# Decoder layer on one core: self-attention scores as 64x64 blocks instead of 128x128 tiles

## Chip, cores and metric

The kernel runs on one core of one Trainium2 chip. Its time is device microseconds of one launch. A core has five engines that run their own instruction streams and meet at semaphores: TensorE (PE, matmuls and transposes into the eight PSUM banks), VectorE (DVE), ScalarE (ACT), GpSimd (POOL) and SyncE (SP, which issues the DMAs here).

## What is computed

One pre-norm decoder layer in float32 on x of 16 sequences x 64 tokens x 256 features:

```python
x = x + attn(layernorm(x), w_qkv, w_out)          # 16 heads of 128, rotary, causal
x = x + xattn(layernorm(x), ctx_512, ctx_512, ...) # 16 query heads, 4 key heads of 16
x = x + ffn(layernorm(x), A, B, Wr, br)            # best of 8 low-rank experts per token
```

The change is in `attn`. For each sequence and head:

```python
scores = einsum('bhid,bhjd->bhij', q, k) * scale
scores = where(causal, scores, -inf)
out = einsum('bhij,bhjd->bhid', softmax(scores, -1), v)
```

Tokens of different sequences never meet, and a sequence has 64 tokens.

## The kernel before

The 1024 tokens are 8 tiles of 128, so a tile holds two sequences. Tiles 0 to 3 are chunk 0, tiles 4 to 7 chunk 1 (`CT` = 4 tiles, `CN` = 512 tokens). The 16 heads are taken in 8 pairs, one pair per iteration; an iteration has four units u = 0 to 3, each one chunk (u // 2) and one head of the pair (u % 2), 32 units in all. Iteration 0 ("first") also prepares weights of later stages, iterations 1 to 6 are a hardware loop, iteration 7 ("end") and a short "last" one drain the pipeline. Cross-attention and the experts follow.

The work of a unit is spread over three units of time, and each engine's order is written out by hand in its `iteration` function. TensorE runs in unit u: `project_qk` (L784, query and key, 12 matmuls of 512 columns, the operands split in a high and a low part), `scores` of unit u-1 (L795), `transpose_probs` of unit u-2 (L804), then the value projection (L829, odd u) or the output projection of the pair before (L845, even u), then `attend` of unit u-2 (L815).

`scores` multiplies, for each tile t of the chunk, all 128 queries by all 128 keys into 128 columns of bank BS. Half of each 128x128 result belongs to pairs of tokens of different sequences. `mask_and_max` on VectorE adds a 128x128 mask (zero only where the sequence agrees and the key is not later) to all 512 columns (L1165) and takes the row maximum (L1168). ScalarE's `exponentials` (L632) runs four exponentials of 128 columns, each with its row sum; VectorE takes reciprocals (L1175); GpSimd's `normalise` multiplies (L482). `transpose_probs` transposes four 128x128 blocks into bank BT_, ScalarE's `copy_probsT` (L641) copies all 512 columns to `probsT`, and `attend` multiplies each tile's values (128 tokens) by its `probsT`. Entries between sequences are zero there.

The other lines that matter: ScalarE's `swap` (L623, L624) exchanges the halves of the projections, VectorE's `rope` (L1155 cosine, L1157 sine) and GpSimd's `rope_add` (L474) finish the rotary embedding; `ao_high` (ScalarE, L653) and `ao_low` (VectorE, L1188) split the attention output; `add_out` (VectorE, L1182) adds the output projection to x. On GpSimd, `lo_qk`, `lo_v` and `lo_o` (L444 to L452) make the low parts of the weights, and the memset of `vblk` (L455) runs before the first rotary sum. SP loads the constants (L381, L386) at the start, and weights one iteration ahead.

In the cross-attention stage, L926 adds a mask by a full-width matmul in one pass (bf16, 512 columns), L929 are scores whose stationary operand has 64 columns, with the two sequences of a tile in the two halves of the output partitions, L1026 are four transposes, and L1052 are products with 32-column stationary operands and 64 moving columns. A float32 matmul shows as two records in the trace, a float32 transpose as one.

Of the kernel before, what the change touches and what calls it, by code (L numbers as in the profile page):

```python
# [7 lines left out]
ALU = mybir.AluOpType  # L8
ACT = mybir.ActivationFunctionType
# [27 lines left out]

_COLS = {}
_at = 0
for _name, _n in (("ident", P), ("mask", P), ("xmask", S), ("cosq", S), ("sinq", S), ("cosk", S), ("sink", S),  # L40
                  ("xcosq", XD), ("xsinq", XD), ("xcosk", XD), ("xsink", XD), ("first", E)):
    _COLS[_name] = (_at, _at + _n)
    _at += _n
# [12 lines left out]
def constants():  # L56

    c = np.zeros((P, CONST_N), np.float32)

    def put(name, a):  # L60
        lo, hi = _COLS[name]
        c[:, lo:hi] = a

    put("ident", np.eye(P))
    p, j = np.arange(P)[:, None], np.arange(P)[None, :]
    put("mask", np.where((p // S == j // S) & (j <= p), 0.0, NEG))
    put("xmask", np.where(np.arange(S)[None, :] <= p % S, 0.0, NEG))
    cos, sin = rope_tables(S, HD)
    scale = np.float32(HD) ** np.float32(-0.5)
    put("cosq", cos.T * scale)  # L70
    put("sinq", sin.T * scale)
    put("cosk", cos.T)
    put("sink", sin.T)
    cos, sin = rope_tables(S, XD)
    cos, sin = np.tile(cos, (2, 1)), np.tile(sin, (2, 1))
    scale = np.float32(XD) ** np.float32(-0.5)
    put("xcosq", cos * scale)
    put("xsinq", sin * scale)
    put("xcosk", cos)
    put("xsink", sin)  # L80
    put("first", np.arange(E, 0, -1)[None, :])
    return c


def decoder_kernel(nc, x, ctx_in, w_qkv, w_o, q_norm_w, k_norm_w, wx_o, ffn_a, ffn_b, ffn_wr, ffn_br, consts, out):
# [6 lines left out]
    with ExitStack() as stack:  # L92
# [3 lines left out]
        def sem(name):  # L96
            return stack.enter_context(nc.semaphore(name))
# [37 lines left out]
        def sbm(name, shape, dt=F32):  # L135
            return main_mem.enter_context(nc.sbuf_tensor(name, shape, dt))
# [12 lines left out]
        cos_t = [sbm(f"cos_t{i}", [P, CN]) for i in range(2)]  # L149
        sin_t = [sbm(f"sin_t{i}", [P, CN]) for i in range(2)]  # L150
        qk = [[sbm(f"qk{h}{i}", [P, CN]) for i in range(2)] for h in range(2)]
        masked = [sbm(f"masked{h}", [P, CT, P]) for h in range(2)]
        nmax = [sbm(f"nmax{h}", [P, CT]) for h in range(2)]
        expd = [sbm(f"expd{h}", [P, CT, P]) for h in range(2)]
        rsum = [sbm(f"rsum{h}", [P, CT]) for h in range(2)]
        rrec = [sbm(f"rrec{h}", [P, CT]) for h in range(2)]
        probs = [sbm(f"probs{h}", [P, CT, P]) for h in range(2)]
        probsT = sbm("probsT", [P, CT, P])
        vals = [sbm(f"vals{c}", [P, CT, 2 * HD]) for c in range(2)]
        with ExitStack() as early:  # L160
# [62 lines left out]
        small_loaded = sem("small_loaded")  # L223
        ab_loaded = sem("ab_loaded")
        vblk_zeroed = sem("vblk_zeroed")
        ctx_loaded = sem("ctx_loaded")
        kblk_loaded = sem("kblk_loaded")
        out_stored = sem("out_stored")
# [200 lines left out]
        def _(pool):  # L429
# [22 lines left out]
                pool.tensor_tensor(wo_lo[:, :, :], wo_st[:, :, :], wo_hi[:, :, :].bitcast(F32), ALU.subtract).then_inc(wo_lo_done, 1)  # L452

            lo_qk(0, 0)
            pool.memset(vblk[:, :, :, :], 0.0).then_inc(vblk_zeroed, 1)  # L455

            def prepare_cross(u):
# [18 lines left out]
            def normalise(it, u):  # L476

                h, n = (u - 1) % 2, it * 4 + u - 1
                pool.wait_ge(recip_done, n + 1)
                if needed(n - 1):  # L480
                    pool.wait_ge(probsT_ps_done, n - 1)
                pool.tensor_tensor(probs[h][:, :, :], expd[h][:, :, :],  # L482
                                   rrec[h][:, :].unsqueeze(2).to_broadcast([P, CT, P]), ALU.mult).then_inc(probs_done, 1)

            def iteration(it, mode):
                for u in range(4):
# [89 lines left out]
        def _(act):  # L576
# [59 lines left out]
            def copy_probsT(it, u):  # L636
                n = it * 4 + u - 2
                act.wait_ge(probsT_ps_done, n + 1)
                if needed(n):
                    act.wait_ge(av_done, n)  # L640
                act.activation(probsT[:, :, :], BT_[:, :].rearrange("p (t n) -> p t n", t=CT), ACT.Copy).then_inc(probsT_done, 1)  # L641

            def copy_v(it, c):
                act.wait_ge(v_done, it * 2 + c + 1)
# [113 lines left out]
        def _(pe):  # L758
# [29 lines left out]
            def scores(it, u):  # L788
                h, n = (u - 1) % 2, it * 4 + u - 1
                pe.wait_ge(qk_roped[1], n + 1)  # L790
                if needed(n):
                    pe.wait_ge(mask_done, n)
                for t in range(CT):
                    cols = slice(t * P, (t + 1) * P)
                    mm = pe.matmul(BS[:, cols], qk[h][0][:, cols], qk[h][1][:, cols], start=True, stop=True)  # L795
                mm.then_inc(scores_done, 1)

            def transpose_probs(it, u):
                h, n = u % 2, it * 4 + u - 2
                pe.wait_ge(probs_done, n + 1)  # L800
                if needed(n):
                    pe.wait_ge(probsT_done, n)
                for t in range(CT):
                    mm = pe.transpose(BT_[:, t * P:(t + 1) * P], probs[h][:, t, :], ident)  # L804
                mm.then_inc(probsT_ps_done, 1)

            def attend(it, u):
# [268 lines left out]
        def _(dve):  # L1076
# [83 lines left out]
            def mask_and_max(it, u):  # L1160
                h, n = (u - 1) % 2, it * 4 + u - 1
                dve.wait_ge(scores_done, n + 1)
                if needed(n - 1):
                    dve.wait_ge(exp_done, n - 1)
                dve.tensor_tensor(masked[h][:, :, :], BS[:, :].rearrange("p (t n) -> p t n", t=CT),  # L1165
                                  C("mask").unsqueeze(1).to_broadcast([P, CT, P]), ALU.add).then_inc(mask_done, 1)
                dve.wait_ge(mask_done, n + 1)
                dve.tensor_reduce(nmax[h][:, :], masked[h][:, :, :], AX_X, ALU.max, negate=True).then_inc(max_done, 1)  # L1168

# [240 lines left out]
```

## Time and profile before

| what | us |
|---|---|
| median of 3 runs | 371.28 |
| lowest and highest of them | 369.28, 372.46 |
| span of the profiled execution (first to last instruction) | 370.6 |
| TensorE busy in it | 342.1 (92%) |
| VectorE busy | 270.1 (73%) |
| ScalarE busy | 248.7 (67%) |
| GpSimd busy | 216.9 (59%) |

The three runs are times of whole launches; the profile is one further execution, of which only the span is known, so what lies around the span can only be taken from the comparison with the median. Busy time of an engine is the time in which it has an instruction running; matmuls are pipelined, so records overlap and the mean duration of one is longer than its share of the busy time. The chain that ended last is followed back from the last instruction; a piece on it is work that nothing else covered.

### The profile page before, as it was taken

How to read it: one execution, taken by the hardware profiler on the slowest of the kernel's cores; microseconds unless marked ns; L12 is line 12 of the kernel's file. 1: busy time of each engine (PE TensorE's matmuls, PEld its weight loads, DVE VectorE, ACT ScalarE, POOL GpSimd, SP SyncE). 2: the span in 40 equal slices, each digit the busy share in tenths (PEclk: the TensorE clock that was granted, in tenths of full speed). 3: DMA queues.
4: the chain of work that ended last, by engine and by line, in shares of the span. 5: the costliest groups of instructions: out<-in, count | busy, mean ns of one | idle time of the engine just before them, and what ended most of it. 6: DMA issues, size and time to landing. Idle time of an engine off the chain costs nothing.

```text
span 370.6 us, 7432 instructions
## 1 busy us (share of the span) xinstructions
PE 342.1 (92%) x2510; PEld 294.7 (80%) x2510; DVE 270.1 (73%) x520; ACT 248.7 (67%) x603; POOL 216.9 (59%) x184
## 2 busy tenths in 40 slices
PE   0988999999999999999999999999868889989896
PEld 0776889999999999999999999999853444577786
DVE  4999867766758667576775866667699998855844
ACT  1566688788787887878878778777633567636540
POOL 8756974765575477377557547757424787842100
PEclk9999999999999999999999999999999999969899
DMA  7770120011002002011100200031500000000002
GB/s 224 171 200 1 29 86 1 31 46 39 0 28 85 0 28 85 0 28 31 54 0 28 85 0 28 3 42 18 57 2 0 2 0 4 2 0 2 0 30 85
DMA packets 22050, 14.38 MB, mean 39 GB/s; under 512 B 10632, under 2 KB 21904, under 8 KB 22032
## 3 DMA queue, kind: packets, MB, share of 16 engines
q1 hardware_dynamic: 22032, 14.14, 14.9%
q8 instruction: 11, 0.18, 0.2%
q14 instruction: 7, 0.06, 0.0%
HBM read 12.04 MB, written 1.05 MB: 35 GB/s over the span
## 4 chain that ended last, share of the span: by engine, by line
PE 67%; DVE 17%; ACT 5%; issue 4%; POOL 4%; DMA 1%; SPq 0%; ACTq 0%; POOLq 0%; DVEq 0%
PE bank L784 20%; PE bank L829 10%; PE bank L845 10%; PE bank L795 7%; PE bank L815 7%; PE bank L967 3%; PE bank L804 3%; PE bank L1001 2%; DVE sin_t L1157 2%; DVE xn L1100 2%; DVE fhm_lo L1366 1%; POOL xprobs L553 1%; ACT expd L632 1%; DMA xr<-in_x 1%; DVE xsc L1309 1%
## 5 line engine op out<-in xcount | busy, mean ns | idle before, releaser
L474 POOL TENSOR_TENSOR qk<-cos_t,sin_t 128x512 f32<-128x512 f32 x64 | 82.4, 1288 | 84.2 <-DVE sin_t L1157 84.2
L632 ACT ACTIVATE expd<-masked,nmax 128x128 f32<-128x128 f32 x128 | 49.9, 391 | 34.0 <-DVE nmax L1168 34.0
L1155 DVE TENSOR_TENSOR cos_t<-bank,cst 128x512 f32<-128x512 f32 x64 | 43.8, 685 | 32.6 <-ACT swapped L624 32.6
L623 ACT ACTIVATE swapped<-bank 64x512 f32<-64x512 f32 x64 | 38.1, 595 | 15.5 <-PE bank L784 14.6
L1157 DVE TENSOR_TENSOR sin_t<-swapped,cst 128x512 f32<-128x512 f32 x64 | 47.8, 746 | 0.0
L784 PE MATMUL bank<-xT_hi,wqk_hi 128*128 128x512 f32 x128 | 43.6, 422 | 1.7 <-DVE cos_t L1155 1.0
L784 PE MATMUL bank<-xT_lo,wqk_hi 128*128 128x512 f32 x128 | 40.5, 398 | 0.0
L784 PE MATMUL bank<-xT_hi,wqk_lo 128*128 128x512 f32 x128 | 40.2, 396 | 0.0
L624 ACT ACTIVATE swapped<-bank 64x512 f32<-64x512 f32 x64 | 37.7, 590 | 0.8
L1188 DVE TENSOR_TENSOR ao_lo<-bank,ao_hi 128x512 fp32r<-128x512 f32 x32 | 22.0, 688 | 20.2 <-ACT ao_hi L653 20.1
L815 PE MATMUL bank<-probsT,vals 128*128 128x128 f32 x256 | 34.1, 276 | 2.9 <-DVE ao_lo L1188 1.4
L795 PEld LDWEIGHTS bank<-qk 128*128 128x128 f32 x256 | 32.9, 191 | 3.8 <-POOL qk L474 0.9
L482 POOL TENSOR_TENSOR probs<-expd,rrec 128x512 f32<-128x512 f32 x32 | 33.8, 1055 | 3.6 <-DVE rrec L1175 3.6
L795 PE MATMUL bank<-qk 128*128 128x128 f32 x256 | 34.1, 276 | 1.1 <-POOL qk L474 1.1
L815 PEld LDWEIGHTS bank<-probsT,vals 128*128 128x128 f32 x256 | 31.2, 191 | 3.8 <-ACT probsT L641 3.8
L784 PEld LDWEIGHTS bank<-xT_lo,wqk_hi 128*128 128x128 f32 x128 | 24.6, 192 | 5.5 <-DVE xT_lo L1109 0.2
L784 PEld LDWEIGHTS bank<-xT_hi,wqk_lo 128*128 128x128 f32 x128 | 24.6, 192 | 5.4
L829 PE MATMUL bank<-wv_hi,xT_hi 128*128 128x256 f32 x128 | 27.0, 292 | 0.0
L845 PE MATMUL bank<-wo_hi,ao_hi 128*128 128x256 f32 x128 | 26.4, 288 | 0.3 <-DVE ao_lo L1188 0.2
L784 PEld LDWEIGHTS bank<-xT_hi,wqk_hi 128*128 128x128 f32 x128 | 22.1, 194 | 5.3 <-DVE cos_t L1155 1.7
L829 PE MATMUL bank<-wv_hi,xT_lo 128*128 128x256 f32 x128 | 25.7, 283 | 0.0
L829 PE MATMUL bank<-wv_lo,xT_hi 128*128 128x256 f32 x128 | 25.7, 282 | 0.0
(150 smaller groups left out, 804.3 us busy)
## 6 DMA issues: line engine op xcount, KB each, us to landing
w_st<-in_L_attn_w_qkv SPq DMA_DIRECT2D x24, 256.0 KB, 3.2
wo_st<-in_L_attn_w_out SPq DMA_DIRECT2D x8, 256.0 KB, 2.7
xr<-in_x SPq DMA_DIRECT2D x4, 256.0 KB, 3.9
kblk<-kT SPq DMA_DIRECT2D x16, 64.0 KB, 3.2
out<-xn SPq DMA_DIRECT2D x8, 128.0 KB, 1.7
cx<-in_ctx SPq DMA_DIRECT2D x3, 256.0 KB, 7.1
xn<-in_L_ffn_A SPq DMA_DIRECT2D x1, 512.0 KB, 4.0
xn<-in_L_ffn_B SPq DMA_DIRECT2D x2, 256.0 KB, 5.0
```

Of the source, the lines that this page charges most:

```text
L474: pool.tensor_tensor(qk[h][i][:, :], cos_t[i][:, :], sin_t[i][:, :], ALU.add).then_inc(qk_roped[i], 1)
L482: pool.tensor_tensor(probs[h][:, :, :], expd[h][:, :, :], rrec[h][:, :].unsqueeze(2).to_broadcast([P, CT, P]), ALU.mult).then_inc(probs_do ...
L623: act.activation(swapped[i][0:S, :], bk[S:P, :], ACT.Copy)
L624: act.activation(swapped[i][S:P, :], bk[0:S, :], ACT.Copy).then_inc(qk_swapped[i], 1)
L632: i = act.activation(expd[h][:, t, :], masked[h][:, t, :], ACT.Exp, bias=nmax[h][:, t:t + 1], scale=1.0, accum_out=rsum[h][:, t:t + 1])
L784: mm = pe.matmul(bk[:, :], wqk[a][h][:, k, i, :], xT[b][:, k, c * CN:(c + 1) * CN], start=(j == 0 and k == 0), stop=(j == 2 and k == KC - 1))
L795: mm = pe.matmul(BS[:, cols], qk[h][0][:, cols], qk[h][1][:, cols], start=True, stop=True)
L815: mm = pe.matmul(BAV[:, t * P:(t + 1) * P], vals[c][:, t, h * HD:(h + 1) * HD], probsT[:, t, :], start=True, stop=True)
L829: mm = pe.matmul(bk[:, (t % 2) * D:(t % 2 + 1) * D], xT[a][:, k, toks], wv[b][:, k, :], start=(j == 0 and k == 0), stop=(j == 2 and k == K ...
L845: mm = pe.matmul(bk[:, (t % 2) * D:(t % 2 + 1) * D], ao[a][c][h][:, t * P:(t + 1) * P], wo[b][:, h, :], start=(j == 0 and h == 0), stop=(j ...
L1155: dve.tensor_tensor(cos_t[i][:, :].rearrange("p (b n) -> p b n", n=S), bk[:, :].rearrange("p (b n) -> p b n", n=S), cos.unsqueeze(1).to_br ...
L1157: dve.tensor_tensor(sin_t[i][:, :].rearrange("p (b n) -> p b n", n=S), swapped[i][:, :].rearrange("p (b n) -> p b n", n=S), sin.unsqueeze( ...
```

## The change

The scores of a unit become eight 64x64 products, one for each of the chunk's sequences. With p = 0, 1, e = 0, 1 and a = 0, 1, sequence 4p + 2a + e goes to partition half a and to column block 2p + e of bank BS, so that only 256 columns of the bank are used. The stationary operand has 64 columns, and its place in the array is set by the half of the output partitions. Masked add, maximum, exponentials, row sums and normalisation work on 256 columns (four blocks of 64); the mask is the existing 64-column causal one. Two transposes take 128 columns each, after which partition half e and column block 2p + a hold tile 2p + a's sequence e. `copy_probsT` copies each half into its diagonal place of `probsT` (two instructions of 64 partitions x 256 columns); the other places are zeroed once, by a memset on GpSimd ahead of that of `vblk`, and the first copy waits for it. The 128-column mask leaves the constants. `attend` is unchanged.

```diff
--- before.py
+++ after.py
@@ -37,7 +37,7 @@
 
 _COLS = {}
 _at = 0
-for _name, _n in (("ident", P), ("mask", P), ("xmask", S), ("cosq", S), ("sinq", S), ("cosk", S), ("sink", S),
+for _name, _n in (("ident", P), ("xmask", S), ("cosq", S), ("sinq", S), ("cosk", S), ("sink", S),
                   ("xcosq", XD), ("xsinq", XD), ("xcosk", XD), ("xsink", XD), ("first", E)):
     _COLS[_name] = (_at, _at + _n)
     _at += _n
@@ -62,8 +62,7 @@
         c[:, lo:hi] = a
 
     put("ident", np.eye(P))
-    p, j = np.arange(P)[:, None], np.arange(P)[None, :]
-    put("mask", np.where((p // S == j // S) & (j <= p), 0.0, NEG))
+    p = np.arange(P)[:, None]
     put("xmask", np.where(np.arange(S)[None, :] <= p % S, 0.0, NEG))
     cos, sin = rope_tables(S, HD)
     scale = np.float32(HD) ** np.float32(-0.5)
@@ -149,12 +148,12 @@
         cos_t = [sbm(f"cos_t{i}", [P, CN]) for i in range(2)]
         sin_t = [sbm(f"sin_t{i}", [P, CN]) for i in range(2)]
         qk = [[sbm(f"qk{h}{i}", [P, CN]) for i in range(2)] for h in range(2)]
-        masked = [sbm(f"masked{h}", [P, CT, P]) for h in range(2)]
+        masked = [sbm(f"masked{h}", [P, CT, S]) for h in range(2)]
         nmax = [sbm(f"nmax{h}", [P, CT]) for h in range(2)]
-        expd = [sbm(f"expd{h}", [P, CT, P]) for h in range(2)]
+        expd = [sbm(f"expd{h}", [P, CT, S]) for h in range(2)]
         rsum = [sbm(f"rsum{h}", [P, CT]) for h in range(2)]
         rrec = [sbm(f"rrec{h}", [P, CT]) for h in range(2)]
-        probs = [sbm(f"probs{h}", [P, CT, P]) for h in range(2)]
+        probs = [sbm(f"probs{h}", [P, CT, S]) for h in range(2)]
         probsT = sbm("probsT", [P, CT, P])
         vals = [sbm(f"vals{c}", [P, CT, 2 * HD]) for c in range(2)]
         with ExitStack() as early:
@@ -223,6 +222,7 @@
         small_loaded = sem("small_loaded")
         ab_loaded = sem("ab_loaded")
         vblk_zeroed = sem("vblk_zeroed")
+        probsT_zeroed = sem("probsT_zeroed")
         ctx_loaded = sem("ctx_loaded")
         kblk_loaded = sem("kblk_loaded")
         out_stored = sem("out_stored")
@@ -452,6 +452,7 @@
                 pool.tensor_tensor(wo_lo[:, :, :], wo_st[:, :, :], wo_hi[:, :, :].bitcast(F32), ALU.subtract).then_inc(wo_lo_done, 1)
 
             lo_qk(0, 0)
+            pool.memset(probsT[:, :, :], 0.0).then_inc(probsT_zeroed, 1)
             pool.memset(vblk[:, :, :, :], 0.0).then_inc(vblk_zeroed, 1)
 
             def prepare_cross(u):
@@ -480,7 +481,7 @@
                 if needed(n - 1):
                     pool.wait_ge(probsT_ps_done, n - 1)
                 pool.tensor_tensor(probs[h][:, :, :], expd[h][:, :, :],
-                                   rrec[h][:, :].unsqueeze(2).to_broadcast([P, CT, P]), ALU.mult).then_inc(probs_done, 1)
+                                   rrec[h][:, :].unsqueeze(2).to_broadcast([P, CT, S]), ALU.mult).then_inc(probs_done, 1)
 
             def iteration(it, mode):
                 for u in range(4):
@@ -638,7 +639,10 @@
                 act.wait_ge(probsT_ps_done, n + 1)
                 if needed(n):
                     act.wait_ge(av_done, n)
-                act.activation(probsT[:, :, :], BT_[:, :].rearrange("p (t n) -> p t n", t=CT), ACT.Copy).then_inc(probsT_done, 1)
+                else:
+                    act.wait_ge(probsT_zeroed, 1)
+                act.activation(probsT[0:S, :, 0:S], BT_[0:S, 0:CT * S].rearrange("p (t n) -> p t n", t=CT), ACT.Copy)
+                act.activation(probsT[S:P, :, S:P], BT_[S:P, 0:CT * S].rearrange("p (t n) -> p t n", t=CT), ACT.Copy).then_inc(probsT_done, 1)
 
             def copy_v(it, c):
                 act.wait_ge(v_done, it * 2 + c + 1)
@@ -790,9 +794,12 @@
                 pe.wait_ge(qk_roped[1], n + 1)
                 if needed(n):
                     pe.wait_ge(mask_done, n)
-                for t in range(CT):
-                    cols = slice(t * P, (t + 1) * P)
-                    mm = pe.matmul(BS[:, cols], qk[h][0][:, cols], qk[h][1][:, cols], start=True, stop=True)
+                for p in range(CT // 2):
+                    for e in range(2):
+                        for a in range(2):
+                            toks = slice((4 * p + 2 * a + e) * S, (4 * p + 2 * a + e + 1) * S)
+                            mm = pe.matmul(BS[a * S:(a + 1) * S, (2 * p + e) * S:(2 * p + e + 1) * S], qk[h][0][:, toks], qk[h][1][:, toks],
+                                           start=True, stop=True)
                 mm.then_inc(scores_done, 1)
 
             def transpose_probs(it, u):
@@ -800,8 +807,8 @@
                 pe.wait_ge(probs_done, n + 1)
                 if needed(n):
                     pe.wait_ge(probsT_done, n)
-                for t in range(CT):
-                    mm = pe.transpose(BT_[:, t * P:(t + 1) * P], probs[h][:, t, :], ident)
+                for p in range(CT // 2):
+                    mm = pe.transpose(BT_[:, p * P:(p + 1) * P], probs[h][:, 2 * p:2 * p + 2, :].rearrange("p t n -> p (t n)"), ident)
                 mm.then_inc(probsT_ps_done, 1)
 
             def attend(it, u):
@@ -1162,8 +1169,8 @@
                 dve.wait_ge(scores_done, n + 1)
                 if needed(n - 1):
                     dve.wait_ge(exp_done, n - 1)
-                dve.tensor_tensor(masked[h][:, :, :], BS[:, :].rearrange("p (t n) -> p t n", t=CT),
-                                  C("mask").unsqueeze(1).to_broadcast([P, CT, P]), ALU.add).then_inc(mask_done, 1)
+                dve.tensor_tensor(masked[h][:, :, :], BS[:, 0:CT * S].rearrange("p (t n) -> p t n", t=CT),
+                                  C("xmask").unsqueeze(1).to_broadcast([P, CT, S]), ALU.add).then_inc(mask_done, 1)
                 dve.wait_ge(mask_done, n + 1)
                 dve.tensor_reduce(nmax[h][:, :], masked[h][:, :, :], AX_X, ALU.max, negate=True).then_inc(max_done, 1)
```

## Rows read from the trace of the kernel before

**Rows 1.** Busy time in three stretches (us busy, instructions), granted TensorE clock, DMA.
```profile
0.00:52.00 52.00, 38.62 (x230) 32.70 (x230) 42.21 (x77) 30.79 (x67) 39.34 (x32) 1.00 0.43 111
52.00:256.00 204.00, 203.99 (x1475) 191.24 (x1476) 141.24 (x243) 161.67 (x423) 127.56 (x106) 1.00 0.12 34
256.00:280.00 24.00, 20.06 (x145) 17.20 (x143) 18.88 (x41) 11.43 (x31) 10.52 (x10) 1.00 0.21 23
```

**Rows 2.** Chain that ended last: start us, us, what; first unit and last of steady stretch.
```profile
55.91 0.89 PE bank L795 x8
...
248.00 2.74 PE bank L784 x12
250.73 0.89 PE bank L795 x8
251.62 0.44 PE bank L804 x4
...
254.79 0.89 PE bank L815 x8
```

**Rows 3.** TensorE timeline in the cross-attention stage: start us, us, line, shapes, records.
```profile
318.07 0.38 PE L926 MATMUL bank<-xmaskb,identb 128*128 128x512 bf16 x1
318.38 1.08 PE L929 MATMUL bank<-kblk,qT 128*64 128x512 f32 x4
319.39 0.43 PE L1052 MATMUL bank<-xpT,vblk 128*32 128x64 f32 x16
319.75 0.66 PE L1026 MATMUL bank<-cst,xprobs 128*128 128x128 f32 x4
320.25 0.38 PE L926 MATMUL bank<-xmaskb,identb 128*128 128x512 bf16 x1
```

**Rows 4.** Groups by form: busy us, mean ns | idle before, releaser; VectorE, ScalarE, GpSimd.
```profile
L1165 DVE TENSOR_TENSOR masked<-bank,cst 128x512 f32<-128x512 f32 x32 | 21.7, 679 | 0.0
...
L1168 DVE TENSOR_REDUCE nmax<-masked 128x4 f32<-128x512 f32 x32 | 22.0, 686 | 1.1
...
L1182 DVE TENSOR_TENSOR xr<-bank,xr 128x512 f32<-128x512 f32 x32 | 20.4, 678 | 0.0
...
L1293 DVE TENSOR_TENSOR xr<-bank,xr 128x256 f32<-128x256 f32 x8 | 3.1, 387 | 3.0 <-PE bank L940 3.0
...
L632 ACT ACTIVATE expd<-masked,nmax 128x128 f32<-128x128 f32 x128 | 49.9, 391 | 34.0 <-DVE nmax L1168 34.0
...
L641 ACT ACTIVATE probsT<-bank 128x512 f32<-128x512 f32 x32 | 19.2, 599 | 3.5 <-PE bank L804 1.2
...
L714 ACT ACTIVATE xaoT<-bank 128x128 f32<-128x128 f32 x16 | 4.4, 275 | 10.5 <-PE bank L1052 10.4
...
L482 POOL TENSOR_TENSOR probs<-expd,rrec 128x512 f32<-128x512 f32 x32 | 33.8, 1055 | 3.6 <-DVE rrec L1175 3.6
```

**Rows 5.** Chain in the first iteration.
```profile
25.63 0.61 DVE masked L1165
26.26 0.70 DVE nmax L1168
...
27.29 1.35 ACT expd L632 x7
...
51.36 0.61 ACT probsT L641
```

**Rows 6.** TensorE timeline: output projection that opens the last iteration.
```profile
265.65 0.47 PE L845 MATMUL bank<-wo_hi,ao_hi 128*128 128x256 f32 x2 [0.24 <-DVE ao_lo L1188]
```

**Rows 7.** Chain behind the last query and key projection.
```profile
264.24 1.17 PE bank L795 x8
...
268.75 1.30 DVE xr L1182 x2
```

**Rows 8.** GpSimd timeline before the first rotary sum; idle time in brackets.
```profile
12.84 1.80 POOL L455 MEMSET vblk<- 128x2048 f32 x1
...
19.19 1.29 POOL L474 TENSOR_TENSOR qk<-cos_t,sin_t 128x512 f32<-128x512 f32 x1 [1.98 <-DVE sin_t L1157]
```

## Prediction

> **What bounds the kernel now.** I read the table by stage first [rows 1]. From 52 to 256 us TensorE is busy 203.99 of 204.00 us at a granted clock of 1.00 (the 2.4 GHz level), while ScalarE, the next, is busy 161.67 us (79%). Before 52 us and after 256 us TensorE has gaps. So the kernel has a long middle limited by TensorE alone, and two ends limited by chains through VectorE, ScalarE and GpSimd.
>
> Next I read the chain that ended last [rows 2]. In the middle it is nothing but TensorE, in one pattern per unit (one head, one chunk): query and key projection 2.74, scores 0.89, transposes 0.44, value or output projection, attend 0.89. Scores blocks stand on it from 55.91 to 250.73 us, 25 steps of (250.73 - 55.91) / 25 = 7.79 us, so 26 blocks. What the change does to scores plus transposes, 0.89 + 0.44 = 1.33 us a unit, is paid 26 times, if nothing else becomes late.
>
> Third, I looked for operations like the new ones in the cross-attention stage [rows 3]. The L929 matmuls use a stationary operand of 64 columns with outputs in the two halves of the partitions, as the new scores do; the L1052 ones use 32-column quarters and move 64 columns, the new count.
>
> **TensorE, a unit of the middle.** Now: 4 matmuls of 128 moving columns, two records each, 8 records in 0.89 us, 0.111 each; at 2.4 GHz that is 266 clocks, about two per column. New: 8 matmuls of 64x64, 16 records. A record of 64 columns is then 0.055 us (half of 0.111). Do the halves run side by side? The L929 block has 4 records of 512 columns; two clocks a column at 2.4 GHz is 0.427 each, 1.71 one after the other, and from its start to the next block is 319.39 - 318.38 = 1.01 [rows 3]. Two rounds of a pair are 0.85, and 0.16 is left for the first weight load, which nothing hides, and the change of form at the end. The L1052 block says the same: 16 records in 319.75 - 319.39 = 0.36; in four rounds of four, 4 x 0.055 = 0.22, with 0.14 left. So the new scores are 8 rounds of a pair, 8 x 0.055 + 0.16 = 0.60.
>
> Two small costs come with the change of form. Before L929, the one-pass record of 512 columns (512 / 2.4 GHz = 0.21, taken as 0.22) is followed only after 318.38 - 318.07 = 0.31: 0.09 for entering. After L1052, four transposes take 320.25 - 319.75 = 0.50 against 0.44 in the middle: 0.06, the first weight load no longer hidden. Two transposes at 0.44 / 4 = 0.11 are 0.22.
>
> New sum: 0.09 + 0.60 + 0.06 + 0.22 = 0.97 against 1.33, a saving of 0.36 a unit, 26 x 0.36 = 9.4 us. The bounds: below, the 16 records at L1052's own 0.36 give 0.36 + 0.09 + 0.06 + 0.22 = 0.73, saving 15.6 us in all; above, the halves take turns and hide no load (the slow rival). I take 0.60, since L929 has the same stationary width and the same two halves.
>
> What the trace shows, then, is about 0.09 at each border between full-width and half-width work. The Trainium skill, TensorEngine Tiling (Array Packing), "Key Properties", states that changing the tiling mode drains TensorE, which speaks against this change: two changes per unit. The trace agrees and prices it [rows 3]; without those 0.09 at each border the unit would save 0.54 and the middle 14.0.
>
> **VectorE, ScalarE, GpSimd.** VectorE's masked add and maximum go from 512 to 256 columns. The add of a PSUM and an SBUF operand has both sizes in the trace: 678 ns at 512 (L1182), 387 at 256 (L1293), so 0.29 less, and I take the same for the maximum (686 ns now) [rows 4]; bounds 0 and one half, 0.34. ScalarE's copies from PSUM are 599 ns at 512 columns (L641) and 275 at 128 (L714), 0.84 ns a column; an exponential of 64 instead of 128 columns saves 0.054, four of them 0.21 (bounds 0 and half of 4 x 0.39). The copy of the transposed probabilities becomes two of 64 partitions by 256 columns, 0.38 each by that line, against 0.60: plus 0.17, or plus 0.10 if the two overlap as ScalarE's copies do. GpSimd's normalisation at 1055 ns falls to half at best, and to no gain at worst.
>
> In the middle none of this is on the path. The copy runs behind the transposes (251.62 + 0.44 = 252.06) and attend starts at 254.79 [rows 2], so 0.17 has over 2 us of cover; were that gone, 26 x 0.17 = 4.4 us. Behind the copies on ScalarE stand the exponentials, which get shorter by as much.
>
> At the start it is on the path. For units 1 to 3 the chain goes through the masked add, the maximum and the exponentials [rows 5]: 0.29 + 0.29 + 0.21 = 0.79 each, three times, 2.4, less up to 0.17 for the probability copy at 51.36, on which the first steady attend waits: 2.2 us. ScalarE's swaps and GpSimd's sums in these units wait on VectorE, so they move up with it.
>
> At the end, the last output projection of the loop (265.65) waits for an ao_lo [rows 6] that stands behind one such trio of shortened operations, so it starts up to 0.79 earlier, and the addition of its result (268.75) [rows 7] with it: 0.8 us. The last scores, 1.17 to their end at 264.24, and the trio behind them gain some 1.3 (1.17 less 0.6, and 0.79), but that addition then waits on the projection, so I count only 0.8.
>
> **Other edits.** The new memset of 512 columns is 1.80 / 4 = 0.45 us of GpSimd beside the 2048-column one, and GpSimd sits idle 1.98 us before its first rotary sum at 19.19 [rows 8]: hidden; 0.45 if not. The new wait for it on ScalarE ends long before the first copy. SP sends 128 constant columns less; I count nothing. No DMA, barrier or queue order moves.
>
> **Sum.** 9.4 + 2.2 + 0.8 = 12.4 us. The profiled execution spans 370.6 us; the median of the runs shown is 371.28, so 0.7 is taken for what lies around the span. 370.6 - 12.4 = 358.2 span, 358.9 us in time. The runs shown spread from 369.28 to 372.46, so I add 1.5 either way, and for the two ends, which rest on several engines, 1.5 more: 356 to 362.
>
> **Rivals.**
> 1. *Another engine fills the gap.* ScalarE at 161.67 / 204 x 7.79 = 6.2 us a unit stays at about 6.1 and the period falls to 7.43, so it is 82% busy in strict order with waits on three engines. For it: the closest second [rows 1]. Against: over 2 us of cover. If half of the middle's gain goes into new gaps, 12.4 - 4.7 = 7.7, 363.6 us.
> 2. *Weight loads are not hidden inside a half.* If a round costs load and matmul one behind the other, 2 x 0.055 = 0.11, the unit is 0.09 + 8 x 0.11 + 0.16 + 0.06 + 0.22 = 1.41, 0.08 worse; 26 x 0.08 = 2.1 lost against 3.0 won at the ends: 370.4 us. Against: the 16 records of L1052 in 0.36 leave no room for it [rows 3]. Beside it: the Trainium skill, TensorE: Matmul & The Clock Gate, "Part 3: Packing small matmuls", states that weight loads overlap running matmuls only where the row group differs, which column halves do not; by that rule this rival would hold, and the trace speaks against it.
> 3. *Slower: the halves take turns.* The place is the scores block: 16 records one behind the other with load exposed, 16 x 0.11 + 0.16 + 0.09 + 0.28 = 2.29, 0.96 worse, 25 us over the middle, less 3.0: 393 us. It decides from a round of a pair above 0.114 us, where the unit costs 1.33 + 3.0 / 26 = 1.445. Against: L929 shows pairs running together. It is also the case in which the change does not do what it says, halves that are not independent.
>
> **How the numbers follow.** Forecast 0.75, rival 1 0.12, rival 2 0.09, rival 3 0.04. The time is 358.9. The forecast's 356 to 362 and rival 1 are taken in, and at the low end part of the cheap bound for the scores: 355 to 364.5. One per cent, 3.7 us, is about what a measurement of this kernel can tell from no change. Faster by more: forecast and rival 1, 0.87. Within: rival 2, 0.09. Slower: 0.04.
>
> **What would show it.** In the changed kernel's chain the scores block should be near 0.6 to 0.7 and the transposes 0.28, the period 7.43, TensorE still without gaps in the middle, which starts 2 us earlier. Scores records should begin in pairs. Masked and maximum should fall near 0.39. If TensorE shows idle time before attend or scores, rival 1 is right; if the scores block is near 1.1, rival 2; if near 2, rival 3.

## The result, and the profile after

The changed kernel takes 359.96 us (median of 4 runs, 359.32 to 361.6); the kernel before, in runs beside it, 370.59. The ratio is 0.969, 95% interval 0.963 to 0.974: faster by about 3%. The forecast was 358.9 us. Of the profiled executions the span fell from 370.6 to 359.8 us, 10.8 less, where 12.4 had been worked out. (Every execution on record takes 1.8 to 2.0 us more than its span; the profiled one of the changed kernel took 361.6 us. The medians are 11.3 apart, or 10.6 with the later run of before.) Medians and ratios below leave out executions that the chip ran over 1.5% slower than the fastest of the same kernel. Line numbers have moved: the scores are L801, the transposes L811, masked and maximum L1172 and L1175.

The table by stage of the changed kernel (length, then busy time with instructions of TensorE, its weight loads, VectorE, ScalarE, GpSimd; granted clock; DMA):

```profile
50.00:244.00 194.00, 193.69 (x1610) 172.12 (x1610) 126.24 (x239) 159.94 (x442) 114.79 (x104) 1.00 0.13 35
```

The middle is still TensorE alone, with 0.3 us idle in 194, and shorter than in [rows 1]; by how much is worked out below. ScalarE is busier (159.94 of 194.00 us, 82% instead of 79%) and still not in the way. Behind the middle the granted TensorE clock, a share of its 2.4 GHz level, is below 1.00 here (0.93 from 244 to 268 us); from execution to execution its low stretches lie in different places, mostly of the tail.

The chain that ended last, changed kernel (start us, us, what): the start, a stretch of the middle, and the opening of the last iteration.

```profile
12.54 5.59 DVE xn L1107 x4
...
18.36 0.60 DVE cos_t L1162
...
26.08 0.34 DVE masked L1172
26.45 0.43 DVE nmax L1175
...
49.54 0.38 ACT probsT L644
49.93 0.39 ACT probsT L645
50.36 1.16 PE bank L822 x8
...
54.27 0.62 PE bank L801 x16
...
185.87 2.75 PE bank L788 x12
188.61 0.62 PE bank L801 x16
189.23 0.37 PE bank L811 x2
...
193.36 2.73 PE bank L788 x12
...
197.08 2.83 PE bank L852 x24
...
255.54 3.08 PE bank L852 x24
```

The scores block fell from 0.89 [rows 2] to 0.62, the transposes from 0.44 to 0.37. The units last 193.36 - 185.87 = 7.49 us here. The output projection, L852, shows 2.83. In the same chain of the kernel before, the four xn operations at 12.54 (VectorE centring the second half of the tokens) took 5.13 instead of 5.59, and the output projection took 2.73 in 12 of the 13 units of the middle that have one. The other is the 2.83 at 236.00; four records of L862 stand ahead of the scores in its unit.

```profile
12.54 5.13 DVE xn L1100 x4
...
17.91 0.60 DVE cos_t L1155
...
234.24 0.44 PE bank L862 x4
...
236.00 2.83 PE bank L845 x24
...
252.06 2.73 PE bank L845 x24
```

TensorE timeline of the changed kernel: the first steady scores, one crossing into half-width work and out of it, and the last scores block of the middle. Behind it the same places of the kernel before:

```profile
54.20 0.69 PE L801 MATMUL bank<-qk 128*64 128x64 f32 x16
...
188.00 0.61 PE L788 MATMUL bank<-xT_hi,wqk_lo 128*128 128x512 f32 x2
188.54 0.69 PE L801 MATMUL bank<-qk 128*64 128x64 f32 x16
189.16 0.44 PE L811 MATMUL bank<-cst,probs 128*128 128x128 f32 x2
189.35 0.48 PE L836 MATMUL bank<-wv_hi,xT_hi 128*128 128x256 f32 x2
...
249.13 0.69 PE L801 MATMUL bank<-qk 128*64 128x64 f32 x16
```

```profile
55.75 1.05 PE L795 MATMUL bank<-qk 128*128 128x128 f32 x8
...
187.12 0.61 PE L784 MATMUL bank<-xT_hi,wqk_lo 128*128 128x512 f32 x2
187.57 1.05 PE L795 MATMUL bank<-qk 128*128 128x128 f32 x8
188.46 0.60 PE L804 MATMUL bank<-cst,probs 128*128 128x128 f32 x4
188.82 0.48 PE L845 MATMUL bank<-wo_hi,ao_hi 128*128 128x256 f32 x2
...
258.25 1.05 PE L795 MATMUL bank<-qk 128*128 128x128 f32 x8
```

From start to start: last projection pair to scores 0.54, scores to transposes 0.62, transposes to the next projection 0.19, together 1.35. The kernel before has 0.45, 0.89 and 0.36 at these places, 1.70. So a unit saves 0.35. Inside a scores block the trace has the records in pairs, as the prediction said they should be: the second of a pair starts 0.007 us after the first, and behind the first two pairs a new pair starts every 0.058 us.

Groups by form, changed kernel (busy us, mean ns | idle before, releaser):

```profile
L633 ACT ACTIVATE expd<-masked,nmax 128x64 f32<-128x64 f32 x128 | 43.1, 337 | 13.3 <-DVE nmax L1175 12.9
...
L1175 DVE TENSOR_REDUCE nmax<-masked 128x4 f32<-128x256 f32 x32 | 13.4, 420 | 1.1
L1172 DVE TENSOR_TENSOR masked<-bank,cst 128x256 f32<-128x256 f32 x32 | 13.2, 414 | 0.0
```

On the chain the masked add and the maximum stand with 0.34 and 0.43, where [rows 5] had 0.61 and 0.70. Against [rows 4]: masked 679 to 414 ns, maximum 686 to 420, an exponential 391 to 337, and, by the same table, the copy from 599 to two of 378 and 379 (L644, L645) and the normalisation from 1055 to 627.

**Where the 10.8 us came from.** Four stretches, cut at the same events of the two TensorE timelines. Up to the first steady scores: 55.75 before, 54.20 after, 1.6 gained (forecast 2.2). From there 26 steps on: 258.25 - 55.75 = 202.50 before, 249.13 - 54.20 = 194.93 after, 7.6 gained (forecast 9.4). From that block to the last iteration's output projection: 265.65 [rows 6] - 258.25 = 7.40 before, 255.54 - 249.13 = 6.41 after, 1.0 gained (forecast 0.8). The rest: 370.6 - 265.65 = 104.95 before, 104.26 after, 0.7 gained (forecast nothing); the clock's low stretches lie in different places there, so this is not put down to the change. The shortest executions on record, all at a mean granted clock of 0.995, bear that out: seven of the kernel before span 367.4 or 367.5 us (an eighth 366.4), the changed kernel 357.4 twice. That is 10.0 less, about what the first three stretches make up (10.1).

So three questions were open: why the output projection became 0.1 us longer, what the halves really cost, and why the start gained half a microsecond less than worked out.

### The profile page after: what moved, and what is told of

Read it like the earlier page. It is cut to its first block, busy times and chain, and to the rows that moved or that the text cites. A ratio compares the mean times of both kernels' runs of the same rounds, so it can differ in the third digit from the quotient of the medians.

```text
span 359.8 us, 7850 instructions
## 1 busy us (share of the span) xinstructions
PE 331.3 (92%) x2702; PEld 274.1 (76%) x2702; DVE 254.3 (71%) x520; ACT 248.4 (69%) x635; POOL 203.6 (57%) x185
## 4 chain that ended last, share of the span: by engine, by line
PE 69%; DVE 16%; ACT 5%; issue 4%; POOL 3%; DMA 1%; SPq 0%; ACTq 0%; POOLq 0%; DVEq 0%
PE bank L788 21%; PE bank L836 11%; PE bank L852 11%; PE bank L822 7%; PE bank L801 5%; PE bank L974 3%; PE bank L811 3%; PE bank L1008 2%; DVE xn L1107 2%; DVE fhm_lo L1373 2%; POOL xprobs L554 2%; DVE sin_t L1164 1%; DVE xsc L1316 1%; PE bank L947 1%; DMA xr<-in_x 1%
## 5 line engine op out<-in xcount | busy, mean ns | idle before, releaser
L633 ACT ACTIVATE expd<-masked,nmax 128x64 f32<-128x64 f32 x128 | 43.1, 337 | 13.3 <-DVE nmax L1175 12.9
L822 PE MATMUL bank<-probsT,vals 128*128 128x128 f32 x256 | 35.1, 281 | 3.7 <-ACT probsT L645 2.0
L822 PEld LDWEIGHTS bank<-probsT,vals 128*128 128x128 f32 x256 | 32.0, 195 | 4.6 <-ACT probsT L645 4.6
L657 ACT ACTIVATE ao_hi<-bank 128x512 fp32r<-128x512 f32 x32 | 19.3, 602 | 17.0 <-PE bank L822 17.0
L852 PE MATMUL bank<-wo_hi,ao_hi 128*128 128x256 f32 x128 | 26.8, 290 | 1.5 <-DVE ao_lo L1195 1.5
L801 PEld LDWEIGHTS bank<-qk 128*64 128x64 f32 x512 | 17.5, 137 | 10.4 <-issue 10.1
L852 PE MATMUL bank<-wo_lo,ao_hi 128*128 128x256 f32 x128 | 25.4, 279 | 0.0
```

Of the source, the lines that this page charges most:

```text
L633: i = act.activation(expd[h][:, t, :], masked[h][:, t, :], ACT.Exp, bias=nmax[h][:, t:t + 1], scale=1.0, accum_out=rsum[h][:, t:t + 1])
L801: mm = pe.matmul(BS[a * S:(a + 1) * S, (2 * p + e) * S:(2 * p + e + 1) * S], qk[h][0][:, toks], qk[h][1][:, toks], start=True, stop=True)
L822: mm = pe.matmul(BAV[:, t * P:(t + 1) * P], vals[c][:, t, h * HD:(h + 1) * HD], probsT[:, t, :], start=True, stop=True)
L852: mm = pe.matmul(bk[:, (t % 2) * D:(t % 2 + 1) * D], ao[a][c][h][:, t * P:(t + 1) * P], wo[b][:, h, :], start=(j == 0 and h == 0), stop=(j ...
```

## The experiments

Each is the changed kernel with one edit, unless it says otherwise. Ratios are against the kernel before, with their 95% interval; a single run has none.

**1. Where the buffers lie.** The smaller buffers move everything allocated behind them. Pads put every address back where it was before the change.

```diff
         cst = sb("cst", [P, CONST_N])
+        pad_cst = sb("pad_cst", [P, P])
...
-        masked = [sbm(f"masked{h}", [P, CT, S]) for h in range(2)]
+        masked = [(sbm(f"masked{h}", [P, CT, S]), sbm(f"pad_masked{h}", [P, CT, S]))[0] for h in range(2)]
```

(expd and probs in the same way.)

> The changed kernel with unused tiles behind the constants and behind masked, expd and probs, so that every other tensor lies at the SBUF address that it had before the change; the work is the same. In the changed kernel an output projection block takes 2.83 us against 2.73 before (24 records, one each 118 ns against 113). Theory, the place of the operands in SBUF sets it: the block returns to 2.73, 13 blocks of the middle give 1.3 us, time about 358.6. Rival, it is other engines' traffic at that moment, which the change moved: the block stays at 2.83 and the time near 360.0.

359.82 us (6 runs), ratio 0.969 (0.964 to 0.974). The chain of this run:

```profile
167.26 2.83 PE bank L853 x24
```

The output projection is still at 2.83: addresses don't set it. The rival in the expectation, other engines' traffic at that moment, has no run of its own; what speaks against it follows below.

**2. The order of the halves.** The four 64x64 products of the lower half first, then the four of the upper half.

```diff
-                for p in range(CT // 2):
-                    for e in range(2):
-                        for a in range(2):
+                for a in range(2):
+                    for p in range(CT // 2):
+                        for e in range(2):
```

> The changed kernel with the eight score matmuls in another order: first the four of the lower half, then the four of the upper half. Theory, two halves overlap only where their records stand next to each other in program order: 16 rounds of 0.058 us instead of 8, the block goes from 0.61 to about 1.08 us, 27 units cost 12.5 us, time about 372.5. Rival, each half has a queue of its own that looks far enough ahead: the block stays near 0.61 and the time near 360.0.

367.14 us (10 runs), ratio 0.989 (0.985 to 0.994).

```profile
162.75 0.90 PE bank L801 x16
```

The block takes 0.90 instead of 0.62, and the period goes from 7.48 to 7.77 and from 7.45 to 7.72; 26 steps at 0.28 are 7.3 us, and the medians differ by 7.2. Neither expected figure came: the halves still overlap, but only for part of the block. In the record starts the first record of the upper half comes 0.29 us into the block, behind five of the eight of the lower. The 26 steps take 202.21 us here, 202.50 in the kernel before: in this order the change gains almost nothing in the middle, so the gain hangs on pairs that alternate.

**3. Is TensorE alone still the bound?** Both transposes done twice.

```diff
             def transpose_probs(it, u):
...
-                for p in range(CT // 2):
+                for p in (0, 1, 0, 1):
```

> The changed kernel with each of the two transposes of a unit issued twice, so four again. Theory, the middle is limited by TensorE alone and each transpose costs its 0.109 us: the period goes up by 0.22, 27 units cost 5.9 us, time about 365.9. Rival, something else has become the limit in the middle: the transposes fill gaps and the time goes up by less than 1.5 us.

365.49 us (3 runs), ratio 0.984 (0.976 to 0.993).

```profile
162.49 0.59 PE bank L811 x4
```

The block grew by 0.22, and both periods by 0.22 (7.70 and 7.67). What TensorE is given more of, the middle pays in full (26 x 0.22 = 5.7, the medians differ by 5.5), so TensorE has no slack there. How far off the next engine is, run 4 tells. The output projection was 2.83 here as well, though four transposes stand ahead of it.

**4. The softmax doubled, off TensorE.** Masked add and maximum twice, one exponential more per unit.

```diff
+                act.activation(eagain[:, :], masked[h][:, 0, :], ACT.Exp, bias=nmax[h][:, 0:1], scale=1.0)
...
+                dve.tensor_tensor(again[:, :, :], BS[:, 0:CT * S].rearrange("p (t n) -> p t n", t=CT),
+                                  C("xmask").unsqueeze(1).to_broadcast([P, CT, S]), ALU.add)
...
+                dve.tensor_reduce(nagain[:, :], masked[h][:, :, :], AX_X, ALU.max, negate=True)
```

> The changed kernel with the masked addition and the maximum done twice on VectorE and one more exponential of 64 columns per unit on ScalarE, which puts back about the width that the change took away there (0.3 + 0.3 + 0.24 us a unit). Theory, this is paid only at the two ends, about three units at the start and one at the end: 0.84 x 4 = 3.4 us, time about 363.4, the period of the middle unchanged at 7.46. Rival A, the ends are held by something else: below 1 us, near 360.5. Rival B, VectorE and ScalarE have become the limit of the middle: above 6 us and gaps on TensorE there.

361.94 us (4 runs), ratio 0.977 (0.970 to 0.984): 2.0 above the changed kernel in the median, against 3.4 expected. The middle by the table of stages, and the first steady scores in the chain:

```profile
52.00:246.00 194.00, 193.65 (x1609) 172.13 (x1610) 141.74 (x290) 165.73 (x467) 114.32 (x104) 1.00 0.13 35
```

```profile
56.25 0.62 PE bank L805 x16
```

Even with ScalarE at 165.73 of 194.00 us (85%) TensorE has no gaps, and the periods stay at 7.48 and 7.45. The scores start 56.25 - 54.27 = 2.0 later: the softmax is paid for in the start, three units of it, and nowhere in the middle. (The granted clock fell to 0.50 from 34 to 37 us in this execution, but between 12 and 52 us the chain has pieces of VectorE and ScalarE alone.) The last iteration's output projection starts at 258.01 instead of 255.54, 2.5 later, so the end pays 0.5 more. That is 0.7 a unit at the start on average; the 0.84 of the expectation was too high.

**5. The transposes ahead of the scores.** To see whether the projection's pace, and the price of the border, depend on what stands directly ahead of it.

```diff
+                    if live and has(mode, u, 2):
+                        transpose_probs(it, u)
                     if has(mode, u, 1):
                         scores(it, u)
...
-                    if has(mode, u, 2):
+                    if not live and has(mode, u, 2):
                         transpose_probs(it, u)
```

> The changed kernel with the two transposes of a unit put ahead of its scores on TensorE, so that the value and output projections follow directly on the half-width scores instead of on a transpose. The switches are as many. Theory, the 24 records of an output projection fall into one of two steady rhythms (113 or 118 ns a record) by how the first of them start, which was changed by what stands ahead of them: with another neighbour ahead the block comes out at another length than 2.83 us, 2.73 if the rhythm of before returns, and the time falls by 1.3 us to about 358.7. Rival, any half-width work in the unit makes the block slow: it stays at 2.83 and the time near 360.0.

361.42 us (4 runs), ratio 0.976 (0.971 to 0.980).

```profile
167.24 0.22 PE bank L811 x2
167.46 0.62 PE bank L801 x16
168.07 3.03 PE bank L852 x24
```

The transposes fall to 0.22, without the exit from half-width work, and the projection, which now carries that exit, rises by 0.20. The periods are 0.05 longer (7.53 and 7.50). No gain, and the projection's records keep the slower pace.

**6. The kernel before with two of its four transposes.** No half-width work anywhere in the middle.

```diff
-                for t in range(CT):
+                for t in range(CT // 2):
                     mm = pe.transpose(BT_[:, t * P:(t + 1) * P], probs[h][:, t, :], ident)
```

> The kernel before, full-width scores, with the last two of the four transposes of a unit left out (half of the probabilities are then not transposed). No half-width work stands in the middle. Theory of the two rhythms: the output block may keep 2.73 or go to 2.83, since four transposes in full stream and two differ only in their number; the period falls by 2 x 0.109 = 0.22 us, 26 units 5.7 us, span about 365. Rival, the block is slow because of the half-width work: it stays at 2.73 for certain.

368.1 us in its one run, span 366.2.

```profile
155.64 0.22 PE bank L804 x2
155.86 2.83 PE bank L845 x24
```

The output projection goes from 2.73 to 2.83 in the kernel before, too. So the slow pace needs neither the halves nor the change of form; here two transposes fewer were enough. Their number alone does not decide it: run 3 has four and the slow pace, and so has the projection at 236.00 in the kernel before.

**7. The price of a round.** The scores block issued twice.

```diff
-                for p in range(CT // 2):
+                for p in (0, 1, 0, 1):
                     for e in range(2):
                         for a in range(2):
```

> The changed kernel with the score block of each unit issued twice in a row, 32 records instead of 16 and still one entry into and one exit from half width. Theory, the block is 8 rounds of 0.058 us plus a fixed 0.24 for entry, exit and first load: the period goes up by 8 x 0.058 = 0.46, 27 units cost 12.5 us, span about 372. Rival, the overhead goes with the records: plus 0.70 a unit, 19 us, span about 379.

373.51 us in its one run, span 371.7.

```profile
157.47 1.08 PE bank L801 x32
```

Eight more rounds cost 1.08 - 0.62 = 0.46, 0.058 each, so 0.62 - 0.46 = 0.16 of the block is fixed. The forecast had 8 x 0.055 + 0.16.

**8 to 10. A step of 8, 64 or 128 columns behind the transposes**, to see whether the pace of the projection depends on the moment at which it starts (the diff of the first; the others have 64 and 128 in place of 8).

```diff
+                if not needed(n):
+                    pe.wait_ge(cons_done, 1)
+                mm = pe.matmul(BT_[:, 256:264], identb[:, :], identb[:, 0:8], start=True, stop=True)
                 mm.then_inc(probsT_ps_done, 1)
```

> The changed kernel with one added full-width bf16 matmul of 8 moving columns behind the two transposes of each unit, into unused columns of the same bank. It costs some 0.03 to 0.1 us a unit and changes only how the projection behind it starts. Theory of the two rhythms: in at least one of the three versions of this kind (8, 64, 128 columns) the output block falls to 2.73 us, in others it stays at 2.83, with nothing else changed. Rival, the rhythm follows from something that the entry does not touch: all three stay at 2.83. Span 361 to 363 us with the slow rhythm, 360 to 362 with the fast one.

> As the version with 8 added columns, with 64. Theory: the output block at 2.73 in one of the three; rival: 2.83 in all. Span 361 to 363 us.

> As the version with 8 added columns, with 128. Theory: the output block at 2.73 in one of the three; rival: 2.83 in all. Span 361 to 363 us.

362.06, 363.85 and 363.24 us, one run each. The chains with 8 and with 128 columns:

```profile
153.68 0.01 PE bank L814
153.69 2.93 PE bank L855 x24
```

```profile
153.73 0.06 PE bank L814
153.79 2.88 PE bank L855 x24
```

From the start of the added matmul to the projection's end it is 0.01 + 2.93 = 2.94 with 8 columns, 0.06 + 2.88 = 2.94 with 128, and 0.03 + 2.91 = 2.94 with 64 as well: 0.11 for the addition, whatever its width, and a projection that stays at the slow pace. The expectation that one of three would find the fast pace is missed.

**11 and 12. The added memset.** In the chains of the result, the four centring operations (xn) take 5.59 instead of 5.13 us, ahead of anything that the change shortens. GpSimd's timeline in the changed kernel, and the first of the four centring operations in VectorE's:

```profile
12.45 2.79 DVE L1107 TENSOR_SCALAR xn<-xr,bn,rstd 128x256 f32<-128x256 f32 x1
...
12.82 0.53 POOL L455 MEMSET probsT<- 128x512 f32 x1
13.29 1.81 POOL L456 MEMSET vblk<- 128x2048 f32 x1
...
19.64 1.29 POOL L475 TENSOR_TENSOR qk<-cos_t,sin_t 128x512 f32<-128x512 f32 x1 [1.99 <-DVE sin_t L1164]
```

The new memset is there, GpSimd's idle time ahead of its first rotary sum is as long as before [rows 8], and that sum is 0.45 later. So VectorE is late, not GpSimd. Its first centring operation ends at 12.45 + 2.79 = 15.24, 0.14 after the second memset (13.29 + 1.81 = 15.10); in the kernel before it took 2.33, to 14.79, 0.15 after the memset there (12.84 + 1.80). Run 11 gives the memset to VectorE, into a wait for ScalarE; run 12 puts a second one on GpSimd.

```diff
-            pool.memset(probsT[:, :, :], 0.0).then_inc(probsT_zeroed, 1)
...
             token_var(1)
+            dve.memset(probsT[:, :, :], 0.0).then_inc(probsT_zeroed, 1)
             tokens_low(0)
```

```diff
...
+            pool.memset(again[:, :, :], 0.0)
             pool.memset(probsT[:, :, :], 0.0).then_inc(probsT_zeroed, 1)
```

> The changed kernel, with its one added memset of 512 columns (0.53 us on GpSimd) moved to VectorE, ahead of the first low parts of the tokens, where VectorE waits 0.44 us for ScalarE. In every profile with the memset on GpSimd the first rotary product on VectorE (cos_t) starts on the chain at 18.36 to 18.39 us, in the two without it (the kernel before and the one with two transposes left out) at 17.91 and 17.95. Theory, GpSimd holds VectorE up: while GpSimd works, the four centring operations of the second half of the tokens (0.42 us each when alone) get on only between its instructions, so each added instruction there delays them by its length. Then cos_t starts at 17.9 to 18.1 here, the first steady scores block 0.3 to 0.45 us earlier (53.8 to 54.0 instead of 54.27), and the time is 359.5 us, 0.3 to 0.45 below the changed kernel. Rival, the 0.45 comes from something else in the start (the shorter constant load, the moved buffers): cos_t stays at 18.36, and the time does not fall.

> The changed kernel with a second memset of 512 columns (of a buffer that nothing reads) on GpSimd just ahead of the added one. Theory, GpSimd holds VectorE up: the four centring operations end about 0.45 us later again, the first cos_t on the chain starts at 18.8 us, the first steady scores block at 54.7. Rival, the memset is hidden behind GpSimd's idle 1.99 us before its first rotary sum: cos_t stays at 18.36 and the scores block at 54.27.

The chains of the two, first the memset on VectorE, then two memsets on GpSimd:

```profile
12.54 5.13 DVE xn L1106 x4
...
17.91 0.60 DVE cos_t L1162
...
53.82 0.61 PE bank L800 x16
```

```profile
12.54 6.05 DVE xn L1109 x4
...
18.83 0.60 DVE cos_t L1164
...
54.74 0.62 PE bank L803 x16
```

With none, one and two memsets on GpSimd in that place the first cos_t starts at 17.91, 18.36 and 18.83, the first steady scores at 53.82, 54.27 and 54.74. Each memset costs the path 0.45 to 0.47, which is what it takes on GpSimd from its start to the next instruction's (13.29 - 12.82), as the theory had it. In time this is too little to see in the medians: run 11 took 360.52 us (5 runs), ratio 0.971 (0.965 to 0.978), run 12 364.27 in its one run. The tail's clock moves a run by more. At equal mean granted clock, run 11 spans 356.8 (0.995), 358.2 (0.990), 358.6 and 359.4 us (0.986), the changed kernel 357.4, 358.7 and 359.8: 0.4 to 1.2 less. That it is the better kernel is likely by this, and not shown by its times.

## Why the prediction was right, and where it was off

The mechanism was right: the middle is limited by TensorE alone, the two halves run side by side, and the other engines' changes count at the two ends only. Runs 3 and 4 show it from both sides: 0.22 more on TensorE lengthens each period by 0.22; more on VectorE and ScalarE lengthens none. Runs 2 and 7 and the record starts show the halves running in pairs. By its steps:

- *The unit of the middle.* Predicted 0.36 saved, measured 0.35. The terms: 0.09 on entry, measured 0.54 - 0.45 = 0.09; the scores block 0.60, measured 0.62, of which run 7 shows 0.058 a round and 0.16 fixed; the transposes 0.44 to 0.28, 0.16 less, measured from start to next start 0.36 to 0.19, 0.17 less (on the chain, where a piece ends with its last record, they show 0.37).
- *26 times that, "if nothing else becomes late".* This is the step that failed, by 9.4 - 7.6 = 1.8 us. Another block on TensorE became slower: the output projection, 2.73 to 2.83, in 12 units, 1.2 us; in every second unit the query and key projection, 2.73 to 2.75, 0.26; the unit's 0.01 short is 0.26 again; that is 1.7 of the 1.8. The forecast summed the blocks that change and took the others as fixed. Run 1 excludes addresses as the cause of the 0.10, run 6 shows it without half-width work; runs 3, 5 and 8 to 10 did not bring the fast pace back. Other engines' traffic was not tested by itself; against it, the slow pace is the same 0.118 a record in all these runs, whose units last from 7.4 to 8.0 us. What sets it stays open.
- *The start.* Predicted 2.2, measured 1.6. The chain itself did as worked out: from cos_t (24.26 before, 24.71 after) to the first steady attend (52.01 and 50.36) it is 27.75 and 25.65, 2.1 less, though not in equal parts: from masked add to masked add and on to attend the three units gained 0.70, 0.97 and 0.43, where 0.79, 0.79 and 0.62 had been counted. The maximum and the masked add saved 0.27 each instead of 0.29, the exponentials 0.054 each as estimated, and the copies cost 0.38 each as estimated, without overlap. What was missing is the term "hidden; 0.45 if not" of the added memset: it was not hidden. The forecast looked at GpSimd's idle time, and the one who paid was VectorE. Runs 11 and 12 show it.
- *The end.* Predicted 0.8, measured 1.0 up to the last output projection. The further 0.7 lies in a tail whose clock differs between executions and is not put down to the change; without it the profiled pair is 10.1 apart.
- *Rival 1*, another engine fills the gap: ScalarE came to the 82% that it named, without a gap on TensorE, and run 4 took it to 85%, still without one. *Rival 2*, loads not hidden within a half: 0.11 a round was its price, 0.058 was measured. *Rival 3*, halves that take turns: run 2 makes them do so for part of a block, which costs 0.28 a unit; the order of the change keeps them in pairs.
- *Slips that move nothing.* The 0.7 "for what lies around the span" compares the span of one execution with the median of others: time and span of the same execution lie 1.8 to 2.0 apart, so the profiled one of before, spanning 370.6, took about 372.5, as the slowest of the three runs did. The 358.9 is the median less 12.4 either way, but the span beside it would be about 357. The last scores begin at 264.24 [rows 7] and end 1.17 later; the text has their end there. And 0.54 for a unit without the borders counts 0.09 twice, where the sum has 0.09 and 0.06.

The Trainium skill, SBUF — State Buffer, "SBUF: two separate sides", has a rule that the forecast did not weigh: GpSimd and those VectorE operations that use two ports share a pair of them, and whichever has it keeps it for its whole instruction while the other waits. Runs 11 and 12 agree, 0.45 to 0.47 us of VectorE for each memset, and so does the end of the first centring operation just behind the memset's; that these operations are of the two-port kind is seen here only by that delay. By this rule the term would have stood on the path from the beginning, and the sum at 12.4 - 0.45 = 11.95.

## What to carry to other kernels

Where one engine has no gaps, every block on it is worth its own difference, and doubling a block shows that in one run; but check that the unchanged blocks behind it keep their pace, since 24 records that each lose 4 ns took back a tenth of a microsecond each time. Column halves paid here only while consecutive matmuls alternated between them: the same sixteen records took 0.62 us alternating and 0.90 half by half, and each block pays some 0.16 fixed and 0.09 on entry. An instruction put on an idle GpSimd need not be free while VectorE works beside it: look at what VectorE does in that stretch, and not only at GpSimd's own idle time.

## What was not expected of the hardware

- One instruction stream of 24 records, unchanged, has two paces: 2.73 us (2.73 / 24 = 0.114 a record) only behind the four transposes of the kernel before, in 12 of its 16 output projections, and there not always (2.83 at 236.00 us on the chain, 2.73 again at 252.06); 2.83 (0.118) with two transposes (run 6) and in the changed kernel with every edit tried.
- Two halves issued one behind the other still overlap for part of a block (0.90, where one after the other 16 x 0.058 + 0.16 = 1.09 would be due), so TensorE starts records of the second half while the first still has some to run, but only some.
- An added matmul of 8 columns costs as much as one of 128 behind the transposes, 0.11 us (runs 8 to 10).
- In the first half of the tokens four such centring operations of VectorE start at 8.04 us, and the first lasts until 9.09, just behind GpSimd's memset of kblk (7.14 + 1.80 = 8.94); the others take 0.40 each, with GpSimd idle, and all are done by 10.06. Beside a busy GpSimd in the second half they take over 5 us.
